# Two gated chunks ahead of the second batch's residual and normalisation, and Pool's power behind two low parts

### Which function is being tuned?

```python
x = x + xattn(layernorm(x), ctx, Wq, Wk, Wv, Wo, bo)   # 256 tokens x 256 per batch
n = layernorm(x)
gate = n @ (w_gate / 127).T                            # 256 -> 768
up = n @ (w_up / 127).T
x = x + (silu(gate) * up) @ (w_down / 127).T           # 768 -> 256
```

### What was edited?

VectorE takes the products of chunks 0, 1 and 2 ahead of batch two's residual and statistics (it took 0 and 1), and those of chunk 3 ahead of its normalisation (it took 2). ScalarE makes chunk 2's high part ahead of silu 3 (it came behind). Pool takes the power of batch two's second norm behind the low parts of chunks 0, 1 and 2 (it took it behind chunk 0).

```diff
--- before.py
+++ after.py
@@ -50,6 +50,7 @@
 TWO_ONES = float.fromhex("0x1.0078000000000p-7")
 SILUS = 4
 DOWN_LAG = 3
+EARLY = 3
 LAG = 3
 
 
@@ -341,7 +342,7 @@
                 load_weights(w32, [w32_loaded] * 3, 16)
                 whole_norm(0)
             for f in range(FT):
-                if f == 1:
+                if f == EARLY:
                     rstd_of(3)
                 pool.wait_ge(hid_hi, f + 1)
                 nc.gpsimd.tensor_tensor(hid_l[0][:, f, :], hid_f[0][:, f, :], hid_h[0][:, f, :],
@@ -546,14 +547,12 @@
             copy_last_pv()
             for t in range(NT):
                 divide(1, t)
-            hidden(0, 0)
-
-
-            for f in range(1, FT):
+            for f in range(EARLY):
                 hidden(0, f)
-                if f == 1:
-                    residual_and_stats(1)
-                if f == 2:
+            residual_and_stats(1)
+            for f in range(EARLY, FT):
+                hidden(0, f)
+                if f == EARLY:
                     for t in range(NT):
                         normalise_second(1, t)
             for t in range(NT):
@@ -696,8 +695,10 @@
                 if f == FT - 1:
                     for t in range(NT):
                         xt_high_second(1, t)
-                if f > 0:
+                if 0 < f < EARLY or f > EARLY:
                     hidden_high(0, f - 1)
+                if f == EARLY - 1:
+                    hidden_high(0, f)
             hidden_high(0, FT - 1)
             for f in range(FT):
                 gate_silu(1, f)
```

### What did one profiled run look like?

How to read it: one execution, slowest core, us unless ns; L and a number is a source line. 1 busy time by engine, 2 the same in 40 slices (tenths; PEclk the granted TensorE clock), 3 DMA queues, 4 the chain that set the end, 5 groups by cost and what they waited for, 6 DMA issues and landing times.

```text
span 76.0 us, 1569 instructions; the slowest of 8 cores (75.2 to 76.0 us)
## 1 busy us (share of the span) xinstructions
PE 67.4 (89%) x587; PEld 44.5 (59%) x587; DVE 50.7 (67%) x114; ACT 40.5 (53%) x80; POOL 28.7 (38%) x39
## 2 busy tenths in 40 slices
PE   1999999999987999999998999979999699999800
PEld 1999868555443443334444553639888378898300
DVE  4555028669679698988999959454567972594720
ACT  0620052552548987888668857694633192466300
POOL 5949101200400059999999903000033755000000
PEclk9999999999999999999999999999999999999999
DMA  0798942533459700998000000000000000040022
GB/s 3 211 164 316 309 125 84 169 103 114 162 31 166 224 2 2 138 174 112 0 4 0 9 0 0 0 0 0 9 0 0 0 0 0 0 138 9 0 75 72
DMA packets 5944, 5.56 MB, mean 73 GB/s; under 512 B 560, under 2 KB 5168, under 8 KB 5936
## 3 DMA queue, kind: packets, MB, share of 16 engines
q1 hardware_dynamic: 3744, 3.41, 15.4%
q0 software_dynamic: 1328, 1.18, 11.5%
q10 hardware_dynamic: 864, 0.85, 3.7%
HBM read 4.52 MB, written 0.52 MB: 66 GB/s over the span
## 4 chain that ended last, share of the span: by engine, by line
PE 61%; DVE 21%; issue 5%; ACT 4%; POOL 2%; ACTq 2%; DVEq 0%; POOLq 0%
PE banks L923 11%; PE banks L945 9%; PE banks L781 8%; PE banks L854 7%; DVE neg_max L424 7%; PE banks L937 6%; PE banks L795 3%; PE banks L893 3%; PE banks L726 3%; DVE largest L440 2%; PE banks L761 2%; DVE xn L385 2%; PE banks L798 2%; ACTq L212 2%; DVE stats L360 2%
## 5 line engine op out<-in xcount | busy, mean ns | idle before, releaser
L424 DVE TENSOR_REDUCE neg_max<-banks 128x2 f16<-128x512 f32 x32 | 20.6, 691 | 3.1 <-PE banks L781 3.0
L615 ACT ACTIVATE probs<-banks 128x1024 f32<-128x1024 f32 x16 | 16.3, 1019 | 0.5 <-PE banks L816 0.5
L781 PE MATMUL banks<-k_stack,q_stack 64*128 64x256 f16 x64 | 10.9, 274 | 1.3 <-DVE neg_max L424 0.6
L816 PE MATMUL banks<-q_aug,k_stack 64*128 64x256 f16 x64 | 10.5, 274 | 0.0
L923 PE MATMUL banks<-xt_h,w 128*128 128x256 f16 x48 | 9.2, 273 | 0.5 <-DVE xt_l L466 0.5
L854 PE MATMUL banks<-probs,v_pad 128*32 128x256 f32 x128 | 9.2, 387 | 0.0
L923 PE MATMUL banks<-xt_l,w 128*128 128x256 f16 x48 | 9.2, 273 | 0.0
L609 ACT ACTIVATE q_aug<-banks 128x256 f16<-128x256 f32 x16 | 6.1, 383 | 5.5 <-PE banks L798 5.3
L781 PEld LDWEIGHTS banks<-k_stack,q_stack 64*128 64x128 f16 x64 | 3.6, 94 | 9.1 <-DVE neg_max L424 7.5
L945 PE MATMUL banks<-ident 128*128 128x128 f32 x34 | 6.8, 393 | 1.7 <-POOL ones L270 1.7
L640 ACT ACTIVATE probs<-banks 128x256 f32<-128x256 f32 x12 | 4.6, 380 | 6.1 <-PE banks L923 5.5
(11 more groups left out here) (84 smaller groups left out, 107.4 us busy)
## 6 DMA issues: line engine op xcount, KB each, us to landing
x<-in_x SPq DMA_DIRECT2D x2, 256.0 KB, 5.1
out<-x SPq DMA_DIRECT2D x4, 128.0 KB, 2.3
w<-in_wg POOLq DMA_DIRECT2D x1, 384.0 KB, 7.0
w<-in_wu POOLq DMA_DIRECT2D x1, 384.0 KB, 6.5
w<-in_wd POOLq DMA_DIRECT2D x1, 384.0 KB, 8.5
ctx_f<-in_ctx_t ACTq DMA_DIRECT2D x2, 128.0 KB, 5.2
wq_f<-in_wq SPq DMA_DIRECT2D x1, 256.0 KB, 5.8
wv_f<-in_wv SPq DMA_DIRECT2D x1, 256.0 KB, 7.6
```

Of the source, the lines that this page charges most:

```text
L424: nc.vector.tensor_reduce(neg_max[s % NEG_MAXES][:, :, HALF * e], bank(MAX_BANK[e]).rearrange("q (h k) -> q h k", h=NT), AXX, ALU.max, neg ...
L615: nc.scalar.activation(probs[b][:, p].rearrange("k e j q -> k e (j q)"), banks[:, first:first + 2, :], ACT.Exp).then_inc(pair_exp, 1)
L781: last = nc.tensor.matmul(bank(MAX_BANK[e])[:, N * h:N * (h + 1)], q_stack[b][half(e), column(b, p), P * h:P * (h + 1)], k_stack[b][half(e ...
L816: last = nc.tensor.matmul(bank(SCORE_BANK[s % 2] + e)[:, N * k:N * (k + 1)], k_stack[b][half(e), column(b, p), P * k:P * (k + 1)], q_aug[s ...
```

### How long did it take before?

| what | value |
|---|---|
| time, median of 3 runs (range) | 78.14 us (78.04 to 78.29) |
| span of the profiled execution, slowest core | 76.0 us |
| spans of the eight cores | 75.2 to 76.0 us |
| PE busy | 67.4 us (89%) |
| DVE busy | 50.7 us (67%) |
| ACT busy | 40.5 us (53%) |
| POOL busy | 28.7 us (38%) |
| PE busy in 58 to 61 us | 2.36 of 3.00 us |
| PE busy in 61 to 64 us and in 64 to 68 us | 3.00 of 3.00 and 4.00 of 4.00 us |

### What was predicted before the run?

TensorE was taken to bound the kernel but for an idle hole of about 0.6 us; shrinking the normalisation pair from 1.44 to about 0.8 us would start the second transposes 0.3 to 0.65 us earlier, giving 77.65 us, range 77.35 to 78.15.

### What happened to the run time?

New time over old: 0.9956, so close to no change.

The changed kernel takes 77.89 us, median of 11 runs (77.76 to 78.31), beside 78.25 us for the kernel before, also 11 runs (78.04 to 78.58). The ratio is 0.9956, 95% interval 0.9939 to 0.9973: faster by 0.34 us, 0.21 to 0.48.

A forecast was written before the change was run, and what follows sets the result against it.

The forecast's parts named there:

- Pool's low parts slow the normalisations: Batch two's normalisations on VectorE: Pool's low parts of chunks 1 and 2 beside them make one 0.757 us, against 0.407 us.
- the moved work costs nothing: Pool's two low parts and VectorE's products fit into idle or waiting time; the power still starts at 58.26 us.
- the way to a slower end: Pool's low parts stretch residual and statistics, or chunk 2's product holds the residual; variance slips 0.4 us beyond the saving: 78.5 us.
- The pair of normalisations: Batch two on VectorE: 1.44 us shrinks to about 0.8; chunk 3's low part may cost the second up to 0.35 more.
- TensorE is full from the down product on: Batch two's low parts (about 61.1 us) are ready before the four down chunks end (62.0), so TensorE has no wait.
- the gain reaches the end: Second transposes start 0.3 to 0.65 us earlier, and with TensorE full from there this gain carries to the kernel's end.

### Why was the prediction right, and which term was too large?

The kernel became faster, as forecast, by 0.34 us (ratio 0.9956, interval 0.9939 to 0.9973). The forecast was 77.65 us from a kernel at 78.14 us, a gain of 0.49 us. The main cause is that Pool no longer makes two low parts while VectorE normalises batch two. The kernels are compared below over the stretch from the first gate matmul of the feed-forward to the last additions, which agrees to 0.03 us among the eight cores of each. The change makes it 0.44 us shorter. With the power alone put back behind the first low part, the pair of normalisations was at 1.44 us again in place of 1.17, and 0.28 of these 0.44 us were lost; the other 0.16 us stayed, with the new order on VectorE and ScalarE alone. With only Pool's start moved behind the normalisations, in the unchanged kernel, it ran at a ratio of 0.9959.

- That Pool's low parts slow the normalisations: right. With Pool kept away from both, each took 0.41 us; beside a low part 0.76 to 0.83 us. The Trainium skill's page "SBUF — State Buffer", section "SBUF: two separate sides", says that VectorE and GpSimd share a port pair as an exclusive lock, for a VectorE instruction in a two-port mode or with two SBUF inputs (these only against a GpSimd instruction that reads SBUF); whichever starts first has the pair for its whole instruction, and "the other fully blocks". The traces agree in part: the long normalisation ended at 60.29 us, 0.15 us behind Pool's low part (59.47 to 60.14), which itself kept its 0.67 us. But the normalisation takes 0.41 us alone, so no row shows that all of it was held up. Nor does a row show which of the lock's conditions it met: it has one tensor as input, and alone it takes about as long as the product with an operand in PSUM (0.42 us). So the runs show that Pool's low part slows the normalisation, and by how much; they don't show through what.
- That the moved work costs nothing: right. Residual, statistics and power kept their places to 0.01 us behind the first gate matmul, though Pool's low parts now ran beside residual and statistics; these took 0.42 and 0.43 us as before. So the way to a slower end did not happen.
- The pair of normalisations, forecast to shrink from 1.44 to about 0.8 us with a possible 0.35 more for the second: this is the term that was mis-sized. It measured 1.17 us. The low part of chunk 3 did meet the second normalisation, on every core, and that cost about 0.42 us, 0.825 in place of 0.41 (with Pool away from both, the pair takes 0.74 us). The gain there was 0.27 us, just under the forecast's 0.3 to 0.65. The forecast had worked out that this low part's input is ready near 59.35 us, in the middle of the pair, and still left the meeting open.
- That TensorE is full from the down product on: right for the changed kernel, where batch two's first gate and up matmuls take 1.75 us without a wait. But the forecast overlooked that this was not so in the kernel before: there TensorE also waited 0.16 us for batch two's low part, since ScalarE made the high part of chunk 3 and silu 5 ahead of batch two's high parts. With the product of chunk 3 earlier, ahead of the normalisations, this wait went, and it stayed away when Pool's power alone was put back. It came back when that product was put behind the normalisations. The forecast had no term for this gain; by luck it made up for part of the missed one.
- That the gain reaches the end: right. The stretch up to the last additions is 0.44 us shorter on every core, and the time by 0.34 (0.21 to 0.48).

The change also works against itself. The product of chunk 3 ahead of the normalisations makes Pool's low part of chunk 3 ready just then. With this product put behind them, the kernel took 77.55 us (ratio to before 0.9907, interval 0.9876 to 0.9938); with it left ahead and only the low part held back, 77.53 us (0.9919, 0.9891 to 0.9947). The times don't tell these two apart.

### What carries over to other kernels?

When one engine's work slows another's, look at what the one off the chain of waits does during the other's instructions on it: here a Pool subtraction that nobody waited for yet about doubled a normalisation that TensorE waited for (0.41 to 0.83 us). Order such off-path work into the stretch before, or hold it until the critical pair is done, but look at when it is next needed, since holding too much makes the next wait. And when a reordering makes some work ready earlier, ask what it will then run beside.

### What did the runs show of the hardware?

A Pool subtraction (float32 in, 128x256) that starts beside VectorE's normalisation (tensor_scalar, float32, SBUF to SBUF) lengthens it from 0.41 to as much as 0.825 us, and stays at 0.67 us itself. Not every VectorE instruction is touched: beside the same Pool instruction the residual addition with one operand in PSUM took 0.42 us, the statistics 0.43, and the products 0.42, the same as alone.
